# Splitting a four-step sum over four pairs, and copying expert weights two pairs ahead, in a fused state-space and mixture-of-experts kernel

## What was changed

Two things. The addition of tile i (`combine`) is cut into its four instructions: `sum_after(n)` names the steps (i, j) that follow pair n, with step number 4i+j after pair 150 + (4i+j)*25//24, so about one addition after each pair, 24 in 25 pairs, from pair 150 to pair 282. `summed_after(n)` names the tiles whose last step follows pair n; SP uses it for the loads of parts and the stores of outputs. And DVE's order in pair n becomes `copy_weights(n+2)`, `e_hidden(n)`, `e_out(n-1)`, one `sum_step`; the tables for pairs n+2 and n+3 are loaded at even n in front of the copy. The copy for pair n+2 waits for `e_gu(n)`. The late groups call `combine(i)`, the same four steps together.

```diff
-        def combine_after(n):
-            return [i for i in range(HT) if PAIRS + 6 + i * 13 // 3 == n]
+        SUMS = 4
+        def sum_after(n):
+            return [(j // SUMS, j % SUMS) for j in range(HT * SUMS) if PAIRS + 6 + j * 25 // 24 == n]
+        def summed_after(n):
+            return [i for i, j in sum_after(n) if j == SUMS - 1]
...
-                for i in combine_after(n + 6):
+                for i in summed_after(n + 6):
                     load_part(i)
-                for i in combine_after(n - 2):
+                for i in summed_after(n - 2):
                     store_out(i)
...
-            def combine(i):
+            def sum_step(i, j):
                 y = gathered_at[i % RING]
-                dve.wait_ge(gathered[i % RING], 16 * K * (i // RING + 1))
-                do(tt(y[:, 0:4, :], y[:, 0:4, :], y[:, 4:8, :], ALU.add))
-                do(tt(y[:, 0:2, :], y[:, 0:2, :], y[:, 2:4, :], ALU.add))
-                do(tt(y[:, 0, :], y[:, 0, :], y[:, 1, :], ALU.add))
+                if j == 0:
+                    dve.wait_ge(gathered[i % RING], 16 * K * (i // RING + 1))
+                if j < SUMS - 1:
+                    m = K >> j + 1
+                    do(tt(y[:, 0:m, :], y[:, 0:m, :], y[:, m:2 * m, :], ALU.add))
+                    return
...
+            def combine(i):
+                for j in range(SUMS):
+                    sum_step(i, j)
...
             copy_weights(0)
+            copy_weights(1)
             for n in range(ALL):
-                if n + 1 < ALL:
-                    if n % 2 == 1:
-                        load_tables(n + 1)
-                    copy_weights(n + 1)
+                if n + 2 < ALL:
+                    if n % 2 == 0:
+                        load_tables(n + 2)
+                    copy_weights(n + 2)
                 e_hidden(n)
                 if n >= 1:
                     e_out(n - 1)
-                for i in combine_after(n):
-                    combine(i)
+                for i, j in sum_after(n):
+                    sum_step(i, j)
```

More of the change, by code:

```diff
@@ L448, in _ @@
                     load_rows(n + RING)
-                for i in combine_after(n + 6):
+                for i in summed_after(n + 6):
                     load_part(i)
-                for i in combine_after(n - 2):
+                for i in summed_after(n - 2):
                     store_out(i)
-            assert not combine_after(ALL - 2) and not combine_after(ALL - 1)
+            assert not summed_after(ALL - 2) and not summed_after(ALL - 1)
             sp.wait_ge(wgu_ready, ALL)
```

## The computation

```python
x = x + _L0_attn_ref(xn, ...) + _L0_ffn_ref(xn, ...)
...
# branch 2, routed part: 8 of 32 experts for each token
combine = (one_hot(tki, E) * tkw[..., None]).sum(1)
g = silu(einsum('th,eih->tei', h, w_gate))
u = einsum('th,eih->tei', h, w_up)
routed = einsum('tei,ehi->th', g * u * combine[:, :, None], w_down)
```

## Where the time went without the edit

| | |
|---|---|
| median of 3 runs | 1950.06 us (1949.67 to 1950.9) |
| the profiled execution | 1952.9 us |
| its span, from the first to the last instruction | 1951.2 us |
| busy share of the span | PE 91%, PE weight loads 69%, POOL 54%, DVE 53%, ACT 33% |
| granted TensorE clock, mean | 0.971 of 2.4 GHz |
| expert stage | about 549 to 1577 us |

### One profiled run, no edit

The page is one execution under the profiler, slowest core; times in us unless marked ns, Lnnn a source line. Parts: engine busy times, 40 slices in busy tenths (PEclk is TensorE's granted clock), DMA queues, the critical chain, the costliest instruction groups (busy, mean ns, idle before and its releaser), DMA issues.

```text
span 1951.2 us, 30921 instructions
## 1 busy us (share of the span) xinstructions
PE 1771.2 (91%) x9896; PEld 1343.0 (69%) x9896; DVE 1037.7 (53%) x2464; ACT 653.4 (33%) x1349; POOL 1044.2 (54%) x1058
## 2 busy tenths in 40 slices
PE   6798898999989999999999888888988869999995
PEld 3454565666578888888988777777777756666663
DVE  6587455333234454444545555555656545556554
ACT  5621222222224444444444343333333422222220
POOL 0003777777777777730004645454544147777776
PEclk9899998999989999999999999999999979999997
DMA  6804334563778988875557877777777653333333
GB/s 209 255 15 145 137 125 180 177 245 123 268 232 278 283 275 278 278 229 170 173 171 221 250 238 228 228 232 219 230 231 225 202 169 114 116 110 102 105 105 105
DMA packets 262613, 374.53 MB, mean 192 GB/s; under 512 B 30916, under 2 KB 227640, under 8 KB 261688
## 3 DMA queue, kind: packets, MB, share of 16 engines
q1 hardware_dynamic: 212392, 227.51, 38.3%
q0 software_dynamic: 49920, 145.03, 22.7%
q10 hardware_dynamic: 144, 0.03, 0.0%
HBM read 189.47 MB, written 182.98 MB: 191 GB/s over the span
## 4 chain that ended last, share of the span: by engine, by line
PE 64%; DMA 16%; DVE 12%; issue 3%; SPq 2%; ACT 1%; DVEq 1%; POOL 1%; POOLq 0%; ACTq 0%
PE ps L1170 18%; DMA arena<-sorted_rows 15%; PE ps L1254 13%; PE ps L1187 10%; PE ps L1268 9%; PE ps L1243 5%; DVE arena L1037 2%; DVE xe L949 2%; PE ps L1152 1%; PE ps L1123 1%; PE ps L1090 1%; PE ps L1139 1%; DVE xe L950 1%; SPq L444 1%; PE ps L1162 1%
## 5 line engine op out<-in xcount | busy, mean ns | idle before, releaser
L519 POOL DMA_INDIRECT xe<-results,slots x512 | 523.0, 1022 | 568.5 <-DMA results<-arena 240.8
L1254 PE MATMUL ps<-arena 128*128 128x128 f32 x4608 | 588.4, 281 | 45.4 <-DVE arena L1020 44.5
L1254 PEld LDWEIGHTS ps<-arena 128*128 128x128 f32 x4608 | 538.7, 192 | 115.2 <-ACT arena L642 60.4
L508 POOL DMA_INDIRECT sorted_rows<-big,slots x256 | 258.1, 1008 | 84.3 <-issue 77.8
L1268 PE MATMUL ps<-big,arena 128*128 x1152 | 297.3, 381 | 0.3 <-DVE arena L1028 0.3
L508 POOL DMA_INDIRECT sorted_rows<-xe,slots x256 | 251.6, 983 | 78.1 <-issue 78.1
L1170 PE MATMUL ps<-arena,w 128*128 128x512 f32 x640 | 287.7, 592 | 0.0
L934 DVE TENSOR_TENSOR arena<-arena,ps 128x512 f32<-128x512 f32 (+1 forms) x128 | 88.0, 688 | 330.0 <-ACT arena L610 328.8
L1020 DVE COPY arena<-big 128x512 f32 x576 | 228.9, 439 | 63.6 <-issue 63.3
L610 ACT ACTIVATE arena<-ps 128x512 f32<-128x512 f32 (+1 forms) x128 | 76.3, 596 | 544.9 <-PE ps L1170 501.0
L647 ACT ACTIVATE arena<-ps 128x256 f32<-128x256 f32 x288 | 110.6, 384 | 426.1 <-PE ps L1254 426.1
(11 more groups left out here) (160 smaller groups left out, 1204.9 us busy)
## 6 DMA issues: line engine op xcount, KB each, us to landing
arena<-sorted_rows SPq DMA_DIRECT2D x288, 288.0 KB
results<-arena SPq DMA_DIRECT2D x288, 256.0 KB, 2.7
big<-in_x SPq DMA_DIRECT2D x32, 512.0 KB, 4.4
sorted_rows<-big SPq DMA_DIRECT2D x2, 4608.0 KB, 23.8
xe<-results,slots POOLq DMA_INDIRECT x512, 3.1
out<-xe SPq DMA_DIRECT2D x64, 128.0 KB, 2.0
sorted_rows<-big SPq DMA_DIRECT2D x48, 144.0 KB, 1.8
big<-in_wexp SPq DMA_DIRECT2D x1, 5632.0 KB, 19.4
```

The costliest lines, as they stand in the source:

```text
L508: pool.indirect_dma_start(out=sorted_rows[half], out_offset=bass.IndirectOffsetOnAxis(ap=slots[:, half * HT + t, k:k + 1], axis=0), in_=ro ...
L519: pool.indirect_dma_start(out=gathered_at[i % RING][:, k, :], out_offset=None, in_=results[half], in_offset=bass.IndirectOffsetOnAxis(ap=s ...
L1254: last = mm(ps[:, 2 + n % 2, (2 * s + u) * P:(2 * s + u + 1) * P], wgu[n % 2][:, s, at_w:at_w + INNER], rT[n % 2][:, (2 * s + c) * P:(2 * ...
```

## Forecast, written ahead of the run

PE was taken to carry the expert stage, idling when four additions on DVE delayed the weight copy. Terms -54.4 + 11 + 1.5 gave -42 us, hence 1908 us, range 1891 to 1926.

## On the chip

The kernel now needs 1.2% less time.

The changed kernel takes 1925.51 us (median of 4 runs, 1914.84 to 1930.43), the kernel before 1949.87 in the same comparison. The ratio is 0.9881, with a 95% interval from 0.9853 to 0.9908: 18 to 29 us less. The forecast was 42 less. So the direction was right and the gain little more than half of what was forecast; the absolute median lies at the upper edge of the range, and the ratio applied to the 1950.06 us of before gives 1926.9, just outside. It is the place that rival A was given. Counted from the gate of pair 150 to the last gate, the part of the stage with sums took 491.8 us instead of 517.7, 25.9 less.

What follows compares the result with a forecast made beforehand.

Steps and rivals of the forecast that it cites:

- rival A: Two-pair rows' loop: the rows take the gain back at a landing of some 4.8 us; 1925 us, chance 0.18.
- The 0.2 us for denser traffic: Row transfers: 21 GB/s more traffic lengthens a landing by an estimated 0.2 us, or 0.1 a pair in the loop.
- Rival C: DVE behind the weight copy, all 288 pairs: the copy holds up e_out, so the kernel is slower; 1980 us, chance 0.04.
- Rivals B and D: Rows' waits: one had them fall too, 1882 us, chance 0.14; the other had them absorb the gain, 1943, 0.02.
- +0.08 a pair: Rows' wait from pair 150 on: growth claimed for each of 137 pairs, with gathers running 78% of the time.
- +11 us: Rows' wait in the part with sums: total claimed growth over 137 pairs; bounds -17 and +46 us.
- 103 or so pairs that no stall spared: Stretch 1062 to 1566 us: pairs counted as exposed to the rows' wait, of which 52 waited.
- the stretch with scatters: First half while rows are scattered: 84 pairs at 3.405 us, rows' wait 0.219 a pair, nearly the same as with sums.
- -54.4: PE in front of e_gu: waits for the late weight copy removed, 1.70 us each, 32 times; low end 43.6 us.
- The ledger that spoke for 54.4: Stretch 1062 to 1566 us: 134 x 3.174 + 52.7 + 28.4 gives 506 us against 504.
- +1.5 us: DVE: cost of the copy now standing in front of e_hidden and e_out, late some 16 times.
- 0.3 late less 0.15 of slack: Even pairs' e_out on DVE, where a large addition precedes the table load (0.34 us): lateness claimed some 16 times.

Runs made afterwards that it cites:

- e6: The changed kernel with one gather instead of eight for each tile of the first half's sums: 1878.48 us, ratio 0.9654 to the kernel before.
- e3: The changed kernel with a fifth buffer for the sorted rows, asked for one pair earlier: 1843.16 us, ratio 0.9477 to the kernel before.
- e4: The changed kernel with SyncE asking for the rows of pair n+4 before storing pair n: 1881.87 us, ratio 0.9668 to the kernel before.
- e2: The changed kernel with the sums whole again, copies still two pairs ahead: 1947.25 us, ratio 0.9998 to the kernel before.
- e5: The kernel before (whole sums, copies one pair ahead) with a fifth buffer for the rows: 1895.26 us, ratio 0.9742 to the kernel before.
- e7: The changed kernel with table loads moved to odd pairs, between e_out and the addition: 1921.98 us, ratio 0.9871 to the kernel before.

## Review

### Why the forecast went wrong, step by step

**Right.** What bound the kernel: the four additions in a row in front of the copy, at PE's cost. The wait for the copy went to nothing, the first half stayed as it was, POOL kept waiting for outputs, and the rows came next. The 0.2 us for denser traffic showed in the stores. Rival C did not occur: beside gathers the median of the copies is 427 ns and the largest 667, and in odd pairs `e_out` comes 0.02 us after ScalarE's, as in the first half. Rivals B and D did not occur either. Rival A had the time and the road, at a chance of 0.18. Its size was partly luck: it rested on a landing of 4.8 us that holds every pair, and the median landing was 4.0, with 61 of 134 pairs waiting.

**The step that failed: the rows' term, "+0.08 a pair" and "+11 us".** I took the rows' wait of before, 0.212 us a pair, and added only the denser traffic. Measured is 49.2/134 = 0.367 a pair, 0.155 more, which over 137 pairs is 21 us. The sentence "after, no pair is spared" was in the text without a number, and the text counted one spared pair for each stall ("103 or so pairs that no stall spared"). The timeline before shows two. Here is one sum, which follows pair 202. L1243 are the transposes of pairs 203, 204, 205 and 207, and L1254 is the stalled `e_gu(204)`:

```profile
1256.19 0.42 PEld L1243 LDWEIGHTS ps<-ident,arena 128*128 128x128 f32 x4 [0.75 <-DMA arena<-sorted_rows]
...
1259.31 0.47 PEld L1243 LDWEIGHTS ps<-ident,arena 128*128 128x128 f32 x4
...
1262.47 1.86 PEld L1254 LDWEIGHTS ps<-arena 128*128 128x128 f32 x16 [1.99 <-issue]
1264.25 0.47 PEld L1243 LDWEIGHTS ps<-ident,arena 128*128 128x128 f32 x4
...
1271.14 0.42 PEld L1243 LDWEIGHTS ps<-ident,arena 128*128 128x128 f32 x4 [0.33 <-DMA arena<-sorted_rows]
```

When a sum follows pair c, the stall stands in front of `e_gu(c+2)`, and the rows of pairs c+2 and c+3 are hardly ever waited for. Counting the weight loads' waits over 0.1 us from pair 151 to 284 in the timelines of both kernels, with the pairs' places taken from the sums of the kernel before:

| | before | after |
|---|---|---|
| the 62 pairs c+2 and c+3 | 1.0 us, 4 waits | 22.8 us, 30 waits |
| the 72 other pairs | 28.9 us, 51 waits | 27.9 us, 38 waits |

The exposed pairs waited 0.40 us each before and 0.39 after. All of the growth is in the pairs that had been spared; of the "+11 us" for denser traffic no trace of either kernel shows anything in the rows' wait. Where a transpose waited, it started 4.53 us after its load was asked for before and 4.66 after, in the median. Divided by the 72 exposed pairs the term would have been 0.40 less 0.212, 0.19 a pair or 26 us, against the measured 21. I had leaned instead on the stretch with scatters (0.219 a pair) as a likeness. It was none, since it says nothing about how long rows land beside gathers; e6 shows these to be worth 0.9 us of landing. That e3 and e4 gain 78 and 41 us shows that the rows' loop was the bound in both halves. In e2 the same exchange is total: the stall goes, and the rows, with the clock drops that follow their longest waits, take all of it.

**A term that was mis-sized: "-54.4".** The 52.7 us in front of `e_gu` held, in each of 30 waits, the 0.22 us for ScalarE's copy, which stays. After the change that wait stands in all 134 pairs, 30.1 us, where it was 24.0 in 102:

```profile
PEld ps L1254 <- ACT arena L642: 24.0, 102, 1.0
```

The term is then (52.7 - 6.6)/31 x 32 = 48 us. The ledger that spoke for 54.4 held this 0.22 twice, since it is also in the 3.174 us (12.0 us in the 54 pairs of the quiet stretch); held once, it comes to 499.8 us against 504 and no longer closes. The direct measurement of the stall, with the rows out of the way, is e5 less e3: 1895.26 - 1843.16 = 52, 1.63 a sum, and 52 by the ratios too; so the truth lies between 48 and 52, and this error was some 2 to 6 us.

**A term that was missing.** A long wait of PE can be followed by a drop of the granted clock, and the one shown added 1.6 us to the next `e_gu`. The profiled execution after has one drop more than the one before.

With these, -48 + 21 + 2 = -25 us, against -26 by the gates from pair 150 on, -24 by the medians and -28 by the spans. The lateness of `e_out` ("+1.5 us") is inside the 21: in even pairs from 150 to 282 it was 0.17 us in the mean, 0.65 or more in a tenth of them, larger than "0.3 late less 0.15 of slack". Over all these pairs it was 0.09 us, where with the whole sums of the kernel before it had been 0.32, so it cannot be what made the rows' wait grow. The table load behind a waited addition takes 1.2 us, not the 0.34 that I took from one row of the chain. e7 shows that this hardly mattered for the time.

What stays open: the count by pairs rests on one profiled execution of each kernel, and why a stall spares just the pairs c+2 and c+3 is not worked out. e6 shows only that the rows' wait nearly vanishes with the gathers, not which property of theirs lengthens the landing. Whether an even load would give anything is untested.

### What to carry to other kernels

When two waits take turns on one engine, the sum of one is not what its removal gives: divide the other wait by the pairs that were exposed to it, not by all, find these pairs in the timeline and not by a guess, and walk the loop that comes next with its latency. Here an order of work that alone gave nothing gave 49 us once a fifth buffer had been added; where the chain shows a transfer's latency in a loop, deepen the prefetch or issue the load before the store first, and only then judge the rest.

### What the runs showed of the hardware

- An idle of PE of 2.1 us was followed by 3.4 us at the lower granted clock (1.2 GHz), in which 16 matmuls took 3.64 us instead of 2.04. Idles of 2.15 and 2.47 us in the same trace were not followed by a drop. Seven drops came within 300 us in e2, where the waits for rows reached 3.6 us.
- Row loads of 288 KB landed in a median of 3.1 us at 174 GB/s, 3.7 at 276 beside scatters, 4.0 at 239 beside gathers (all in the changed kernel) and 4.4 at 273 beside gathers in e3, where PE waited for none. The load in GB/s alone does not give the landing.
- Loading two pairs' tables to registers behind an addition that DVE waits for exposed 1.2 us; placed behind an `e_out` that it does not wait for, it cost nothing that could be seen.
